# GpSimd's memsets between gathers left out, and another order at both ends of layer 1

## What was changed

The memset behind each gather and its semaphore are gone. At the start, the keys are turned in banks 5 to 7, only the second group of edge rows is turned ahead of window 0, and the GRU weights, the relation products and the biases are done behind window 0's weighed rows; the third and fourth groups are loaded later and turned behind windows 4 and 6. At the end, `attend_next_to_last` and `attend_last` put TensorE's blocks of the first target sum between the steps of the last two windows; that sum has counts and a bank of its own, and the last logits are formed behind the next-to-last window's update.

```diff
+        def sum_bank(t):
+            return (5, 7)[t % 2] if t >= 2 else t
+
+        def own_third(t):
+            return ps(6, W, D, 2 * D) if t == NW - 3 else ps(2, W, 0, D)
...
+            def load_first_counts():
+                sp.wait_ge(oht_made, NW - 1)
+                sp.wait_ge(st_counts, 32 * AHEAD)
+                for lo, hi in SIXTEENTHS:
+                    sp.dma_start(first_many[lo:hi, :], counts_table[lo:hi, :]).then_inc(l_first, 16)
...
             def windowed():
                 load_window(0, 0)
+                load_rows(sp, 1, early_rows, GROUPS[1][1])
                 load_window(1, 1)
+                load_window_behind(0, 0)
                 load_gru()
-                load_rows(sp, 1, early_rows, GROUPS[1][1])
-                load_rows(sp, 2, *GROUPS[2])
-                load_rows(sp, 3, *GROUPS[3])
-                for t in range(NW - 2):
+                load_window_behind(1, 1)
+                place_parts()
+                store_h2(0, 0)
+                for t in range(2, NW - 2):
                     prefetch(t, t % 2)
+                    for g in (2, 3):
+                        a, b = GROUPS[g]
+                        middle = (a + b) // 2
+                        if t == 2 * g - 2:
+                            load_rows(sp, g, a, middle)
+                        if t == 2 * g - 1:
+                            load_rows(sp, g, middle, b)
+                load_first_counts()
...
                             in_offset=bass.IndirectOffsetOnAxis(ap=src_col[:, t, j:j + 1], axis=0),
                         ).then_inc(g_zs[t % 3][c], 16)
-                        pool.wait_ge(idle_set, t * C + j + 1)
-                        nc.gpsimd.memset(idle, 0.0).then_inc(idle_set, 1)
 
             def windowed():
-                pool.sem_inc(idle_set, 1)
                 pool.wait_ge(st_zu, 16 * 2 * 5)
                 each_window(source_rows)
                 pool.wait_ge(zd_made[2], NW)
                 pool.wait_ge(st_counts, 32 * AHEAD)
-                load_counts(0)
+                pool.wait_ge(g_zs[(NW - 1) % 3][2], 16 * (CHUNKS[2][1] - CHUNKS[2][0]) * ((NW - 1) // 3 + 1))
                 load_counts(1)
                 for t in range(2, AHEAD):
-                    pool.wait_ge(sum_made, t - 1)
+                    if t > 2:
+                        pool.wait_ge(sum_made, t - 1)
                     load_counts(t)
...
+            def columns_as_numbers(g):
+                a, b = GROUPS[g]
+                dve.wait_ge(l_rows[g], 16 * (b - a))
+                block = late_rows[:, (a - FIRST) * 128:(b - FIRST) * 128]
+                nc.vector.tensor_copy(block, block.bitcast(int32)).then_inc(v_rowf, 1)
...
+            def attend_first():
+
+                differ(0)
+                weigh_rows(0, 0)
+                find_cuts(0, 1)
+                one_hots(1, 1)
+                logits(1, 0, 1, 0)
+                dve.wait_ge(agg_made, 1)
+                weigh(0, ps(5, W, 0, SUMS))
+                keep_means(0)
+                relation_one_hots(1)
+                renew(0)
+                biases()
+                dve.wait_ge(v_bias, 3)
+                three_parts(bfull[:, :], bias3, 0)
+                logits(1, 0, 1, 1)
+                logits(1, 0, 1, 2)
+                scan(1, 1)
+                find_most(1)
+                dve.wait_ge(a_relw, 3)
+                three_parts(relw_low[:, :], low3, 5)
+
+            def attend_next_to_last(t, h):
 
                 differ(t)
                 weigh_rows(t, h)
-                pairs = 1 <= t <= AHEAD
-                if not last:
-                    find_cuts(i + h, 1 - h)
-                    one_hots(t + 1, 1 - h)
-                    logits(t + 1, i + h, 1 - h, 0)
-                if not first:
-                    shift(t - 1)
-                if not last:
-                    logits(t + 1, i + h, 1 - h, 1)
+                find_cuts(t // 2 + h, 1 - h)
+                one_hots(t + 1, 1 - h)
+                logits(t + 1, t // 2 + h, 1 - h, 0)
+                shift(t - 1)
+                dve.wait_ge(agg_made, t + 1)
+                weigh(t, ps(5, W, 0, SUMS))
+                remainder(t - 1, 1 - h)
+                keep_means(t)
+                relation_one_hots(t + 1)
+                rest_of_rows(t - 1)
+                renew(t)
+                shift(t)
+                logits(t + 1, t // 2 + h, 1 - h, 1)
+                remainder(t, h)
+                logits(t + 1, t // 2 + h, 1 - h, 2)
+                scan(t + 1, 1 - h)
+                find_most(t + 1)
+                rest_of_rows(t)
...
-                for g in (1, 2, 3):
-                    a, b = GROUPS[g]
-                    dve.wait_ge(l_rows[g], 16 * (b - a))
-                    block = late_rows[:, (a - FIRST) * 128:(b - FIRST) * 128]
-                    nc.vector.tensor_copy(block, block.bitcast(int32)).then_inc(v_rowf, 1)
-                biases()
-                dve.wait_ge(v_bias, 3)
-                three_parts(bfull[:, :], bias3, 0)
-                overlapped(attend)
+                attend_first()
+                for t in range(1, NW - 2):
+                    attend(t, t // 2, t % 2)
+                    if t in GROUP_BEHIND:
+                        columns_as_numbers(GROUP_BEHIND[t])
+                attend_next_to_last(NW - 2, 1)
+                attend_last(NW - 1, 0)
...
+            def attend_first():
+                dense_part(0)
+                target_rows(1)
+                sum_rows(0, 0)
+                turn_means(0)
+                add_means(0)
+                turn_weights()
+                pe.wait_ge(x1_made, 1)
+                relation_products()
+                turn_logits(1)
+                turn_most(1)
+                turn_row(1)
+
...
+            def attend_next_to_last(t):
+                pe.wait_ge(x1_made, 2 * t - 1)
+                dense_part(t)
+                target_rows(t + 1)
+                sum_rows(t, t % 2)
+                turn_own(t - 1)
+                sum_blocks(0, 0, 2)
+                turn_means(t)
+                sum_blocks(0, 2, 3)
+                add_means(t)
+                turn_row(t + 1)
+                sum_blocks(0, 3, 4)
+                pe.wait_ge(x1_made, 2 * t + 1)
+                all_own_products(t - 1)
+                sum_blocks(0, 4, 9)
+                turn_logits(t + 1)
+                sum_blocks(0, 9, 13)
+                turn_most(t + 1)
+                sum_blocks(0, 13, 18)
+
+            def attend_last(t):
+                pe.wait_ge(hTw_kept, t + 1)
+                sum_rows(t, t % 2)
+                pe.wait_ge(own_kept, 2 * t - 2)
+                dense_part(t)
+                turn_own(t - 1)
+                turn_means(t)
+                sum_blocks(0, 18, 19)
+                add_means(t)
+                all_own_products(t - 1)
+                sum_blocks(0, 19, NW)
+                pe.wait_ge(own_kept, 2 * t)
+                turn_own(t)
+                sum_blocks(1, 0, 5)
+                all_own_products(t)
+
+            def all_own_products(t):
+                relation_products_of_own(t)
+                for c in range(CH):
+                    own_products(t, c)
+
+            def sum_rows(t, h):
...
-                bank = (5, 7)[t % 2]
+                bank = sum_bank(t)
                 for a in range(lo, hi):
                     if a == 0:
-                        if t < AHEAD:
-                            pe.wait_ge(l_counts[t % 2], 32 * (t // 2 + 1))
+                        if t == 0:
+                            pe.wait_ge(prod_made, 3 * (NW - 1) + 1)
+                            pe.wait_ge(l_first, 32)
+                        elif t == 1:
+                            pe.wait_ge(prod_made, 3 * (NW - 1) + 2)
+                            pe.wait_ge(l_counts[1], 32)
+                        elif t < AHEAD:
+                            pe.wait_ge(l_counts[t % 2], 32 * ((t + 1) // 2))
                         else:
                             pe.wait_ge(many_kept, GROUPS_OF_FIVES * (t - AHEAD + 1))
                         if t >= 2:
                             pe.wait_ge(sum_kept, 2 * t - 2)
-                        if t == 1:
+                        if t == 3:
                             pe.wait_ge(own_kept, 2 * NW)
                     if t == 0:
                         pe.wait_ge(last_third, a + 1)
                     v = thirds(a)
-                    rows = many[t % 2][:, a * W:(a + 1) * W]
+                    rows = (many[t % 2] if t else first_many)[:, a * W:(a + 1) * W]
...
                 turn_keys()
+                target_rows(0)
                 pe.wait_ge(a_keys, 4)
-                target_rows(0)
-                turn_weights()
-                relation_products()
+                pe.wait_ge(v_rowf, 1)
+                turn_rows_of_edges(1)
                 turn_row(0)
                 turn_logits(0)
                 turn_most(0)
-                for g in (1, 2, 3):
-                    pe.wait_ge(v_rowf, g)
```

(195 more changed lines are left out.)

39 lines of the change are left out of this document (2 added, 37 removed).

## The computation

```python
h = relu(layernorm(x))
# layer 1: attention over each node's incoming edges
ZU = einsum('nd,kdr->knr', h, U)
logits = (ZU[:, src] * ZU[:, dst]).sum(-1) / sqrt(R)
exp_l = exp(logits - segment_max(logits, dst)[:, dst])
alpha = exp_l / (segment_sum(exp_l, dst)[:, dst] + 1e-16)
agg = segment_sum(alpha * ZU[:, src], dst)
ssa = einsum('k,knr,kdr->nd', softmax(head_w), agg, U)
Zh = 0.5 * h + 0.5 * ssa
res = Zh - (Zh @ Dmat.T) @ Dmat
x = x + relu(Zh + 0.5 * (res @ Dmat) - 0.05)
# layer 2: relational sums into a GRU cell
h = relu(layernorm(x))
red = segment_sum(h[src] + relvectors[edge_type], dst)
x = x + gru_cell(red, h, w_ih, w_hh, b_ih, b_hh)
```

## Where the time went without the edit

| What | Value |
|---|---|
| Time, median of 3 runs | 1041.13 us (1037.07 to 1041.29) |
| Profiled execution | 1040.8 us, span 1038.9 us |
| Busy: PE, DVE, ACT, POOL | 875.4, 633.3, 416.4, 626.1 us |
| Chain that ended last, by engine | POOL 54%, PE 34%, issue 7% |
| Gathers (L725), count, busy | 306 of 301.2 us and 144 of 141.0 us |
| Memsets (L730), count, busy | 450, 142.6 us, mean 317 ns |
| First gather starts, last memset starts | 47.50 us, 703.05 us |

### Its profile

One profiled execution on the slowest core, in us unless ns is written; L12 is line 12 of the kernel. 1 busy time (PEld: TensorE's weight loads), 2 busy tenths in 40 slices (PEclk: granted clock), 3 DMA queues, 4 the chain that ended last, 5 costly groups with the idle time before them and its releaser, 6 DMA issues.

```text
span 1038.9 us, 14242 instructions
## 1 busy us (share of the span) xinstructions
PE 875.4 (84%) x4828; PEld 686.0 (66%) x4828; DVE 633.3 (61%) x1285; ACT 416.4 (40%) x804; POOL 626.1 (60%) x969
## 2 busy tenths in 40 slices
PE   6833688897888977888888966689999999999996
PEld 5732676776777755777777754466666776777774
DVE  5341577799977777877777744443233433388853
ACT  5423216565655545555565543322211111124441
POOL 4698888888888888888888888881010010000000
PEclk9956557689886777866786887856999999999999
DMA  9361335545655544544454443313344344421111
GB/s 200 70 166 37 77 70 132 130 118 143 158 150 123 118 119 116 139 118 118 120 137 121 118 101 90 92 43 83 105 137 127 122 120 136 125 84 50 51 51 37
DMA packets 54646, 112.99 MB, mean 109 GB/s; under 512 B 15435, under 2 KB 32968, under 8 KB 51443
## 3 DMA queue, kind: packets, MB, share of 16 engines
q1 hardware_dynamic: 34632, 81.38, 24.2%
q0 software_dynamic: 18880, 30.57, 17.8%
q10 hardware_dynamic: 1056, 0.07, 0.1%
HBM read 80.99 MB, written 30.86 MB: 108 GB/s over the span
## 4 chain that ended last, share of the span: by engine, by line
POOL 54%; PE 34%; issue 7%; DVE 1%; SPq 1%; DMA 1%; ACT 1%; ACTq 0%; POOLq 0%; DVEq 0%
POOL shared L725 27%; POOL zs_third L725 13%; POOL cnt_rows L730 13%; PE bank L1957 13%; PE bank L1956 6%; PE bank L1983 5%; PE bank L1984 2%; PE bank L1833 1%; PE bank L1883 1%; PE bank L1934 1%; PE bank L1808 1%; PE bank L1711 1%; PE bank L1980 1%; PE bank L1975 1%; DMA xs<-in_x 1%
## 5 line engine op out<-in xcount | busy, mean ns | idle before, releaser
L725 POOL DMA_INDIRECT shared<-zu_table,src_col x306 | 301.2, 984 | 52.0 <-issue 48.8
L1808 PEld LDWEIGHTS bank<-zus,shared 125*128 125x128 f32 x900 | 148.1, 260 | 15.9 <-issue 14.4
L1808 PE MATMUL bank<-zus,shared 125*128 125x64 f32 x900 | 148.8, 345 | 8.8 <-ACT shared L1519 5.9
L725 POOL DMA_INDIRECT zs_third<-zu_table,src_col x144 | 141.0, 979 | 23.0 <-issue 23.0
L1000 DVE TENSOR_TENSOR setup<-iota_b,bank 128x500 bf16<-128x500 bf16 (+1 forms) x252 | 139.9, 607 | 8.1 <-PE bank L1920 7.9
L1833 PE MATMUL bank<-layer,oh 128*125 128x84 f32 x900 | 144.2, 338 | 0.0
L730 POOL MEMSET cnt_rows<- 54x240 f32 x450 | 142.6, 317 | 0.3
L1833 PEld LDWEIGHTS bank<-layer,oh 128*125 128x125 f32 x900 | 141.6, 254 | 0.3 <-issue 0.3
L1920 PE MATMUL bank<-setup 128*125 128x125 bf16 x450 | 52.2, 253 | 39.7 <-DVE setup L1000 38.8
L1574 ACT ACTIVATE setup<-bank 125x500 bf16<-125x500 f32 (+1 forms) x126 | 77.5, 678 | 12.2 <-PE bank L1920 11.5
L1920 PEld LDWEIGHTS bank<-setup 128*125 128x125 bf16 x450 | 45.9, 164 | 53.4 <-DVE setup L1000 47.0
(11 more groups left out here) (235 smaller groups left out, 1692.2 us busy)
## 6 DMA issues: line engine op xcount, KB each, us to landing
shared<-in_edges SPq DMA_DIRECT2D x25, 1125.0 KB
counts_table<-setup SPq DMA_DIRECT2D x18, 683.6 KB
own_table<-own_out SPq DMA_DIRECT2D x25, 375.0 KB
shared<-own_table SPq DMA_DIRECT2D x25, 375.0 KB
zus<-counts_table POOLq DMA_DIRECT2D x9, 683.6 KB, 5.3
shared<-counts_table POOLq DMA_DIRECT2D x9, 683.6 KB, 5.0
shared<-zu_table,src_col POOLq DMA_INDIRECT x306, 3.9
h_table<-h2s SPq DMA_DIRECT2D x25, 125.0 KB
```

The lines of the kernel that those rows point to most:

```text
L725: nc.gpsimd.indirect_dma_start(out=zs[t % 3][:, j * KR:(j + 1) * KR], out_offset=None, in_=zu_table, in_offset=bass.IndirectOffsetOnAxis(a ...
L1808: last = mm(ps(c, 128, (j - a) * KR, (j - a + 1) * KR), ohT[:, j * 128:(j + 1) * 128], zus[:, t, :], start=True, stop=True)
```

## Timing with the edit

Faster: a run takes 5.4% less time than it did.

The changed kernel is faster: a ratio of 0.9455 to the kernel before, 95% interval 0.9400 to 0.9509, some 57 us of 1040. Its four runs took 978.6, 991.3, 999.6 and 1007.5 us, and the ratio leaves out the last two, in which the chip granted TensorE less clock (0.83 against 0.84 and 0.86); the medians of all four runs are 1039.7 us before and 995.5 us after. The profiled execution took 991.3 us, with a span of 989.3 us.

A forecast was written before the change was run, and what follows sets the result against it. The prediction took layer 1 to be bound by GpSimd and layer 2 by PE. 1041 + 31 (dearer gathers) - 10 (the end's order) = 1062, less a little for less disturbed gathers: 1060 us, range 952 to 1072 us.

The forecast's parts named there:

- what two adjoining gathers cost: Layer 1's gathers without memsets: 1.20 us each and 0.30 us between, 1.50 us, as in the pairs at the start.
- the forecast's 31 us: Layer 1's loss without memsets: 450 gathers at 0.07 us more each, the memset having hidden a gather's tail.
- neither account: Two cases for layer 1's adjoining gathers: 1.50 us each, 1060 us in all; or 1.25 us, about 950 to 955 us.
- The other way: Layer 1's 128-row gathers keep 0.95 us, 1.25 with gap: 81 us less, about 950 to 955 us; faster by over 0.5%: 0.37.
- Layer 1 is bound by GpSimd: Between 400 and 500 us GpSimd is busy 88.92 of 100 us, the rest issue gaps; no gather waits for another engine.
- The chain's 54% for GpSimd: GpSimd's share of the chain of waits that ended last; the change takes 450 memsets off this chain.
- saves nothing: The new order at the kernel's start gains no time, since no gather waits there.
- about 10 us: Gain at layer 1's end from turning logits first and putting the first target sum in PE's waits.

## Review

### Why the prediction was wrong

**The main cause.** The memsets set the pace of layer 1. With them a gather came every 1.43 us, 25.7 us for a window's 18, while VectorE and TensorE could go faster. With the memsets alone taken out, the ratio was 0.9436 (0.9363 to 0.9510), against 0.9455 (0.9400 to 0.9509) for the full change: the removal explains all of it. VectorE had waited 95.3 us for gathers before and waited 6.6 us in the changed kernel.

**The step that failed: what two adjoining gathers cost.** The prediction took 1.50 us (1.20 us and a gap of 0.30 us) from the only such pairs in the trace, the early gathers of edges, and concluded that the memset hid a tail of the gather, so that taking it out would cost 0.07 us each and 31 us in all. Measured, adjoining gathers take 0.95 us with a gap of 0.30 us, 1.25 us: 0.18 us less each and not 0.07 us more. The early gathers have 125 rows, those of layer 1 have 128. With layer 1's gathers cut to 125 rows and no memsets, each took 1.21 us with the same gap, and the kernel 1065.7 us, beside 1037.6 us of the kernel before. So the row count makes the difference, and at 1.51 us a gather the kernel did become 28 us slower: with the price of that other shape, the forecast's 31 us would have been nearly right. With memsets of one column in place of 240 the period was 1.24 us and the kernel took 978.9 us, so a memset hides no tail. Why 125 rows take longer stays open. The Trainium skill's page "DMA: Bandwidth & Descriptors", in its section "Why a DMA increments its semaphore by 16 and not by 1", says that a transfer is spread over the largest number of engines up to 16 that divides the outermost dimension of both its sides; by that, 128 rows would go to 16 engines and 125 to 5. No run here shows on how many engines the rows went, nor whether GpSimd's 0.95 and 1.21 us have to do with it.

The measured times lie in the stated range of 952 to 1072 us, but that speaks for neither account: the range was drawn to hold both.

**The other way was named, with the right mechanism and too large a size.** As the strongest way to the other side the prediction had 128-row gathers keep their 0.95 us: 1.25 us a gather, 81 us and 10 us of the end gone, 950 to 955 us in all, since TensorE and VectorE have room for most of it. The pace was right; the room was mis-sized. In the middle of layer 1 (windows 4 to 19) the kernel without memsets needs 23.7 us a window against 24.6 us before (355.2 / 15 and 369.1 / 15), because VectorE and TensorE bound it there by turns. One window took 27.52 us with TensorE busy 25.21 us, and the next took 20.24 us with VectorE busy 19.52 us; most others were like one of them. The granted clock was 0.65 in the first and 0.97 in the second; within their row sums, of 7.80 and 4.11 us, it was 0.50 and 1.00, TensorE's levels of 1.2 and 2.4 GHz. Only in the last five windows, where no pair counts are made, did the gathers hold everything: 128.1 us before, 87.4 us without memsets. So 13.9 us and 40.7 us came, not 81 us. Of the 40.7 us, some 12 hang on the clock, which was 0.94 there: with the start's order as well, and as many matmul rows, these windows took 99.3 us at 0.81. With half of the gathers left out of the changed kernel as well the ratio was 0.9504 (0.9438 to 0.9571), no better than with all, so GpSimd's pace no longer counts.

**"Layer 1 is bound by GpSimd" was true of its end and only partly of its middle.** The chain's 54% for GpSimd was right as a chain, but did not say how close the next bound lay. TensorE's 88.94 busy us in 100, in the same row as GpSimd's 88.92, did. That the middle's windows took 24.6 us, less than the 25.7 us of 18 gathers, says the same: they were still using up rows that had been gathered ahead.

**The start's order: "saves nothing" held, and it costs.** With it (and the first target's counts loaded by another queue) and without memsets, the old end kept, the ratio was 0.9589 (0.9541 to 0.9637), against 0.9436 with both old orders, and its four runs (993.1 to 1001.6 us) were all longer than those of the other (973.4 to 988.6 us). In its profile window 0's rows are weighed 37 us earlier (83.4 against 120.3 us), but that lead is gone at window 11. A part went where SyncE issues five loads of edge rows between two windows and ScalarE then waits 10.56 us for its targets. The rest went with TensorE's clock (0.62 granted in the last windows against 1.00), for which no run shows why; in the profile of the full change, which starts the same way, 14.2 us of the lead were left at window 19 and lost by window 24.

**The end's order: "about 10 us" held with the memsets in place, and is not settled without them.** With memsets kept, both orders together gave 0.9889 (0.9839 to 0.9939), about 12 us, and from the last gather to the end of the span it was 326.4 us in place of 336.8. With the old end put back alone in the changed kernel, the ratio went from 0.9455 to 0.9589, some 14 us, but the runs of the two overlap (993.1 to 1001.6 us against 978.6 to 1007.5) and the medians of all four differ by 3.3 us. By the ratios the start's loss and the end's gain cancel in the full change.

### What to carry to other kernels

When a trace offers only one instance of the pattern that a change will create, compare its shape with the one in question before taking its price; here 125 rows against 128 turned a gain into a loss in the forecast. Price the engine that comes next on the path, stage by stage: the gain of relieving one engine was 0.9 us a window where others were almost as busy, and 8 us a window (some 6 with a lower clock) where they were not. A head start at the beginning of a pipeline is worth only what is left of it at the end.

### What the runs showed of the hardware

- A gather of 128 rows took GpSimd 0.94 to 0.95 us and one of 125 rows 1.21 us, with nothing else changed. The 125-row gathers at the start of the kernel before took 1.19 to 1.21 us with 528 bytes a row and 1.20 to 1.41 us with 1700, so the bytes mattered little.
- Behind a gather the next one starts after 0.30 us, behind a memset of 54 x 240 after 0.16 us and behind one of 54 x 1 after 0.19 us.
- The same 486 matmul rows of the last five windows kept TensorE busy 95.8 us at a granted clock of 0.72 (with memsets), and without memsets 75.5 us at 0.94 or 88.1 us at 0.81 (with the new order at the start). So the clock differed between kernels that both had no waits for gathers in these windows, and no run shows what set it.
